# A graph layer on one core: m_hi on VectorE, and b2 shared out anew among POOL, VectorE and TensorE

**Trace summary.** How to read it: one execution, slowest core, us unless ns; L and a number is a source line. 1 busy time by engine, 2 the same in 40 slices (tenths; PEclk the granted TensorE clock), 3 DMA queues, 4 the chain that set the end, 5 groups by cost and what they waited for, 6 DMA issues and landing times.

```text
span 622.8 us, 15742 instructions
## 1 busy us (share of the span) xinstructions
PE 569.7 (91%) x3631; PEld 456.1 (73%) x3631; DVE 534.8 (86%) x1377; ACT 569.2 (91%) x1332; POOL 393.4 (63%) x617
## 2 busy tenths in 40 slices
PE   1008999999999999999999999999999999999997
PEld 0006787788787787887887887877887878878886
DVE  4847999899999899899899899898898898998874
ACT  1575599999999999999999999999999999999993
POOL 7669867757666766766686776766766677632100
PEclk9999999999999999999999999999999999999999
DMA  8467789988989989988888989989889889886424
GB/s 258 141 190 225 234 278 284 298 273 280 292 285 292 301 264 289 295 271 295 282 259 296 301 265 291 292 269 294 285 266 306 284 270 306 262 250 207 128 102 158
DMA packets 123885, 162.22 MB, mean 260 GB/s; under 512 B 19987, under 2 KB 58128, under 8 KB 123852
## 3 DMA queue, kind: packets, MB, share of 16 engines
q10 hardware_dynamic: 53122, 99.67, 48.3%
q1 hardware_dynamic: 64458, 49.32, 26.1%
q0 software_dynamic: 6272, 12.86, 6.9%
HBM read 97.39 MB, written 64.40 MB: 260 GB/s over the span
## 4 chain that ended last, share of the span: by engine, by line
PE 64%; DVE 13%; issue 6%; ACT 6%; POOL 4%; ACTq 3%; DMA 2%; DVEq 0%; SPq 0%; POOLq 0%
PE ps_u L1101 22%; PE ps_o L1111 21%; PE ps_h L1094 10%; PE ps_h L1086 8%; DVE sel L805 4%; DVE stats L634 3%; PE ps_o L1107 2%; ACT hT L976 2%; DVE m_lo L795 2%; ACT m_hi L971 2%; POOL xs_t L508 2%; ACTq L943 1%; ACTq L366 1%; POOL z_t L525 1%; ACT h_t L963 1%
## 5 line engine op out<-in xcount | busy, mean ns | idle before, releaser
L963 ACT ACTIVATE h_t<-x_t,nbias,rstd 128x128 f32<-128x128 f32 x784 | 321.6, 490 | 3.0 <-DVE nbias L784 2.4
L1111 PEld LDWEIGHTS ps_o<-w_sb,uT 128*128 128x128 f32 x1568 | 205.4, 191 | 81.8 <-issue 71.3
L508 POOL DMA_INDIRECT xs_t<-in_x,ind_t x196 | 198.8, 1014 | 41.6 <-issue 37.4
L1101 PE MATMUL ps_u<-hT,w_sb 128*128 128x512 f32 x392 | 207.2, 610 | 5.9 <-ACT hT L976 4.0
L1111 PE MATMUL ps_o<-w_sb,uT 128*128 128x128 f32 x1568 | 206.3, 275 | 0.0
L825 DVE TENSOR_TENSOR o_t<-ps_o,x_t 128x512 f32<-128x512 f32 x196 | 133.5, 681 | 60.9 <-PE ps_o L1111 58.0
L1086 PE MATMUL ps_h<-ident,h_t 128*128 128x128 f32 x784 | 118.6, 274 | 34.6 <-issue 34.6
L634 DVE BATCH_NORM_STATS2 stats<-x_t 128x6 f32<-128x256 f32 x392 | 146.8, 416 | 0.0
L981 ACT ACTIVATE uT<-ps_u,b_sb 128x512 f32<-128x512 f32 x196 | 133.0, 679 | 2.9 <-PE ps_u L1101 2.9
L1094 PE MATMUL ps_h<-sel,m_hi 128*128 128x344 f32 (+1 forms) x392 | 125.4, 334 | 0.3 <-DVE m_lo L795 0.3
L976 ACT ACTIVATE hT<-ps_h 128x512 f32<-128x512 f32 x196 | 115.6, 590 | 5.0 <-PE ps_h L1094 4.7
(11 more groups left out here) (83 smaller groups left out, 252.0 us busy)
## 6 DMA issues: line engine op xcount, KB each, us to landing
out<-o_t ACTq DMA_DIRECT2D x97, 512.0 KB
x_t<-in_x ACTq DMA_DIRECT2D x91, 512.0 KB, 5.5
v_t<-msgs SPq DMA_DIRECT2D x294, 66.0 KB
msgs<-z_t SPq DMA_DIRECT2D x48, 264.0 KB
ea_t<-in_edge_attr SPq DMA_DIRECT2D x48, 256.0 KB, 5.4
xs_t<-in_x,ind_t POOLq DMA_INDIRECT x196, 3.5
x_t<-in_x SPq DMA_DIRECT2D x6, 512.0 KB, 10.1
ind_t<-in_indices SPq DMA_DIRECT2D x43, 4.0 KB, 5.2
```

What stands on the lines that cost most here:

```text
L508: pool.indirect_dma_start(out=xs_t[:, slot, j, :], out_offset=None, in_=x, in_offset=bass.IndirectOffsetOnAxis(ap=ind_t[:, slot, 0, j:j + ...
L963: last = sc.activation(h_t[:, c % H_SLOTS, j, :], x_t[:, c, j, :], ACT.Relu, bias=nbias[:, k, o + j:o + j + 1], scale=rstd[:, k, o + j:o + ...
L1101: te.matmul(ps_u[c % 2][:], w1_sb[:], hT[:, c % 4, :], start=True, stop=True).then_inc(psu_ready, 1)
L1111: last = te.matmul(ps[:, 128 * j:128 * j + 128], uT[:, c % 4, 128 * j:128 * j + 128], w2_sb[:], start=(j == 0 and not b2_by_pe(i, c)), sto ...
```

**Timings so far.**

- time, median of 3 runs (lowest to highest): 625.46 us (623.72 to 626.93)
- the profiled execution's own time: 624.51 us
- its span, first to last instruction: 622.8 us
- TensorE matmul busy: 569.7 us (91%)
- ScalarE busy: 569.2 us (91%)
- VectorE busy: 534.8 us (86%)
- POOL busy: 393.4 us (63%)
- DMA: 162.22 MB, mean 260 GB/s
- granted TensorE clock: 1.0
- chain that ended last, by engine: PE 64%, DVE 13%, issue 6%, ACT 6%, POOL 4%

**Task.**

```python
# x: 100000 x 128, 25000 edges sorted by dst, all float32
h = jnp.maximum(_layernorm(x, axis=-1), 0.0)
msg = jax.nn.relu(h[src] + edge_attr)
agg = jax.ops.segment_sum(msg, dst, num_segments=x.shape[0])
g = (1.0 + eps) * h + agg
out = x + jax.nn.relu(g @ W1 + b1) @ W2 + b2
```

**Modification.** m_hi = max(v_t, 0) is written by VectorE (a tensor_scalar, one step later, just ahead of sel) in place of ScalarE (an activation). Of four blocks, POOL added b2 in one, VectorE in one and TensorE in two; now it is POOL in two, VectorE in one and TensorE in one. The last 12 blocks stay with VectorE.

```diff
-HIGH_LAG = 4
+HIGH_LAG = 5
...
         def b2_by_pool(i, c):
-            return c % BATCH == 0 and not in_tail(i, c)
+            return c % 2 == 0 and not in_tail(i, c)
 
         def b2_by_dve(i, c):
-            return c % BATCH == 2 or in_tail(i, c)
+            return c % BATCH == 1 or in_tail(i, c)
 
         def b2_by_pe(i, c):
-            return c % 2 == 1 and not in_tail(i, c)
+            return c % BATCH == 3 and not in_tail(i, c)
...
-                if (c - B2_POOL_LAG) % BATCH == 0 and not (isinstance(i, int) and i * U + c - B2_POOL_LAG >= N_BLOCKS - B2_TAIL):
+                if (c - B2_POOL_LAG) % 2 == 0 and not (isinstance(i, int) and i * U + c - B2_POOL_LAG >= N_BLOCKS - B2_TAIL):
                     run(add_b2, i, c, B2_POOL_LAG)
...
+            def edge_high(i, c):
+                p, s = c // 2, c // 2 % M_SLOTS
+                dve.wait_ge(v_loaded[p % V_SLOTS], 16 * WINS * (i * (UP // V_SLOTS) + p // V_SLOTS + 1))
+                at_least(dve, psh_ready, 2 * (pair_no(i, c) - M_SLOTS + 1))
+                ve.tensor_scalar(m_hi[:, s, :, :], v_t[:, p % V_SLOTS, :, 0:D], 0.0, None, ALU.max).then_inc(hi_ready, 1)
...
                 if b2_by_pool(i, c):
-                    dve.wait_ge(xb_by_pool, i * UB + c // BATCH + 1)
+                    dve.wait_ge(xb_by_pool, i * (U // 2) + c // 2 + 1)
...
                 run(add_b2, i, c, B2_LAG)
+                if (c - HIGH_LAG) % 2 == 1:
+                    run(edge_high, i, c, HIGH_LAG)
                 if (c - SELECT_LAG) % 2 == 1:
                     run(select, i, c, SELECT_LAG)
...
-            def edge_high(i, c):
-                p, s = c // 2, c // 2 % M_SLOTS
-                act.wait_ge(v_loaded[p % V_SLOTS], 16 * WINS * (i * (UP // V_SLOTS) + p // V_SLOTS + 1))
-                at_least(act, psh_ready, 2 * (pair_no(i, c) - M_SLOTS + 1))
-                sc.activation(m_hi[:, s, :, :], v_t[:, p % V_SLOTS, :, 0:D], ACT.Relu).then_inc(hi_ready, 1)
...
                 run(bias_relu, i, c, RELU_LAG)
-                if (c - HIGH_LAG) % 2 == 1:
-                    run(edge_high, i, c, HIGH_LAG)
```

**Forecast.** TensorE and ScalarE were taken as full, with VectorE becoming joint limit. TensorE loses 10.6 us; VectorE takes back the second gain, part of about 12 us of waits, but hardly the first: 616 us, 8 in 10 between 604 and 632.

**After the run.** The edit cost 15.2% of the run time.

The changed kernel takes 720.13 us in the median of four runs (718.3 to 722.47), against 625.28 us before; the ratio is 1.152, with a 95% interval of 1.147 to 1.157. That is 95 us more, where 9 us less was forecast.

What follows compares the result with a forecast made beforehand.

Steps and rivals of the forecast that it cites:

- VectorE adds b2 as often as before: On VectorE: its number of b2 additions stays the same, so its work grows only by m_hi, 7 us in 100.
- The free time of VectorE: In the steady part: VectorE, busy 91.17 us in 100, takes m_hi's 7 us, needs about 98 and becomes the joint limit.
- The b2 matmul at 0.23 us: On TensorE: a block takes 2.95 us with this matmul, 2.72 without; taking it from 46 blocks saves 10.6 us.
- ScalarE's relief: Moving m_hi takes 8.8 us in 100 off ScalarE; its slack may bring back part of 2 us in 100 lost to waits.
- m_hi at 0.41 us: On VectorE: time of one m_hi of 384 elements, scaled from sel's 0.37 us for 344; 17 make 7 us in 100.
- The way to the other side: VectorE and POOL slow each other, m_hi and sel grow, rel comes late, TensorE waits: about 642 us; slower had 0.22.

**Why the prediction was wrong.**

The forecast was 616 us (604 to 632, faster with 0.60); the kernel took 720.

**The main cause** is that VectorE's operations with two operands in SBUF (its b2 addition, and its message sum, which adds a group's edge attributes) are held up while POOL runs its b2 addition, which reads SBUF. This holds back the layer-norm statistics that stand behind them in VectorE's order; ScalarE waits for these, and TensorE for ScalarE. With POOL's additions replaced by fills of the same length that read nothing (so that b2 is left out in POOL's blocks), and all else of the change in place, VectorE's b2 addition fell from 1.34 to 0.68 us, its message sum from 1.12 to 0.68 us, and the kernel from 720 to 664 us. That is 56 of the 95 us lost; the traces show it as 36 us less of TensorE's wait for hT (82.1 to 46.4 us) and 21 us less of its busy time (586.3 to 565.5 us). TensorE's mean granted clock was 0.96 with the additions and 0.99 with the fills.

The other 39 us have two parts. The new shares of b2 alone, with m_hi still on ScalarE and fills in place of POOL's additions, cost 21 us; m_hi on VectorE in addition makes it 39 (m_hi alone, with b2 shared out as before, also cost 21). To the part of the b2 shares belongs that VectorE's b2 addition now stands ahead of the batch's last statistics in program order. Moving it there in the kernel before, with nothing else changed, cost 26 us, of which a part was again a stretched message sum; moving it back behind them, with the new shares and fills, brought 8 us back, though sel (the selection matrix) then met the fills and took 11 us more of VectorE's time. How much of the 21 us is the order and how much POOL's fuller queue of work, the runs leave open.

The Trainium skill's page "SBUF — State Buffer", section "Who interferes with whom", says that a VectorE instruction with two SBUF inputs contends with a GpSimd (POOL) instruction that reads SBUF, not with one that only writes it; the traces agree, with 1.96 us for VectorE's b2 addition beside POOL's addition and 0.68 us beside a fill. The same section of the Trainium skill says that beside VectorE's modes that use both its ports whoever issues first holds the shared ports and the other is fully blocked; sel, three of which took 2.0 us beside a fill and 1.04 otherwise, is held up as that would have it, though no run here shows in which mode it ran.

**"VectorE adds b2 as often as before": the step that failed.** The prediction took this to mean that VectorE's work stays the same but for m_hi. The count was right, 58 additions both times, but the durations of before were taken over. VectorE's addition rose from 0.71 to 1.34 us and its message sum, which the change doesn't touch, from 0.68 to 1.12 us. Before, POOL's additions were one block in four and lay where VectorE had little to be held up: only two of the 58 b2 additions met one, and took 1.75 and 1.60 us, so the trace of before held the price. Now 30 of 58 meet one.

**The free time of VectorE was counted as if it could be spent anywhere.** The sum put m_hi's 7 us in 100 into some 9 us of idle time and found VectorE just full. With m_hi alone on VectorE, and b2 shared out as before, it was busy for 43 us more, its wait for TensorE's last product fell only from 58.0 to 41.0 us, and the kernel took 21 us longer. That idle time is the end of a ring: time added ahead of the statistics delays ScalarE, ScalarE delays TensorE, and VectorE then waits for TensorE again, for 63.3 us with the whole change.

**The b2 matmul at 0.23 us** of TensorE's time was sized rightly: where nothing waits, a block without it still takes 2.72 us from one transposition to the next, and one with it 2.96. But the 10.6 us that 46 such matmuls less take off TensorE are worth nothing where TensorE waits: the new shares of b2 alone, with m_hi on ScalarE, took 669 us, 43 more than before.

**ScalarE's relief** from m_hi was thought to bring back part of 2 us in 100 lost to waits. It brought nothing that the time shows: in the stretch from 300 to 400 us ScalarE went from 98.9 to 78.4 us busy, and its std (the layer norm's standard deviations) waited 17.4 us for VectorE's statistics.

**m_hi at 0.41 us**, scaled from sel with overlap counted once, was nearly right: from its start to the start of the next operation it took 0.44 us on the mean (0.52 us from start to end).

**The way to the other side** was named: VectorE and POOL slow each other, with 642 us. But it put the stretch on m_hi and sel and the delay on POOL's rel (the edges' row numbers, from which sel is made). sel does stretch beside POOL's addition, three of them to 1.67 us against 1.00, but only 7 of 97 groups of three met one, and its mean even fell from 416 to 404 ns. m_hi took 0.52 us both ways, and no other engine's wait for rel shows in the changed kernel. What was stretched are the two operations that read two tensors.

**What to carry to other kernels.**

Before work is handed to POOL, look in the timeline at what VectorE runs at that moment. Where POOL's operation reads SBUF, as the addition here, count VectorE's operations with two SBUF operands as lasting until POOL is through. Don't spend an engine's idle time without asking where in its order the idle time lies: here work ahead of the statistics went through ScalarE to TensorE, and came back to VectorE as the same wait as before. And where three engines work in a ring, each in program order, the place of one addition in the order can weigh more than the matmuls it saves: one step earlier cost 26 us (with the stretch that it brought), against 10.6 us.

**What the runs showed of the hardware.**

- VectorE's sum of two SBUF tensors, 0.68 us alone, ended 0.56 us after the end of the POOL addition that it met, up to 2.49 us in all. It was so too where VectorE had begun first: in 20 of the 30 cases, by 0.23 to 0.68 us, and POOL's addition took its usual 1.26 us there. VectorE's sum of PSUM and SBUF (0.68 us with and without) and its statistics of one tensor (0.75 us for two, with and without) were not held up by the same additions.
- A POOL fill of 1.28 us held up VectorE's sel, an operation on one tensor and a column of scalars (three took 2.0 us beside it, 1.04 otherwise), but not its sums of two tensors (0.68 us both ways). POOL's addition held up both: with VectorE's b2 addition one step earlier than in the changed kernel, 40 groups of three sels met POOL's addition and took 1.68 us, against 1.03. So a swap of one POOL operation for another moves the collision instead of ending it: with POOL's additions replaced by fills, and VectorE's b2 addition then put one step later, sel rose from 111 to 146 us.
- m_hi (128x384, one tensor) was not held up as sel was: 0.54 us beside a fill against 0.50 otherwise. It took longer for its size; what sets the two apart wasn't tried.
- TensorE's granted clock stood at 0.50 (1.2 GHz) in the 4 us behind an idle time of 4.2 us; the two matmuls of the product with W1 took 2.07 us there, against 1.05 in a block before the wait.
